# A block's output projection moved from between two attention layers into the end of the first layer's loop

**Profile.** The page is one execution under the profiler, slowest core; times in us unless marked ns, Lnnn a source line. Parts: engine busy times, 40 slices in busy tenths (PEclk is TensorE's granted clock), DMA queues, the critical chain, the costliest instruction groups (busy, mean ns, idle before and its releaser), DMA issues. The chain is left out here.

```text
span 646.1 us, 23455 instructions
## 1 busy us (share of the span) xinstructions
PE 599.3 (93%) x9051; PEld 516.4 (80%) x9051; DVE 518.7 (80%) x1576; ACT 420.8 (65%) x1144; POOL 283.7 (44%) x581
## 2 busy tenths in 40 slices
PE   4979999999999999999985899879999999999996
PEld 3769999999999999899975788757777777777774
DVE  5746888888888888888885876479999999999973
ACT  4738988888898889888882655335545455445432
POOL 4314535454543454454434341224555565555523
PEclk9999999999999999999995899879999999999999
DMA  8422122212211221121000000000000000000000
GB/s 232 147 74 49 46 53 59 57 44 56 59 48 41 60 59 49 48 60 48 19 8 18 2 1 2 1 2 10 10 10 10 10 18 11 9 11 9 11 18 16
DMA packets 46635, 24.09 MB, mean 37 GB/s; under 512 B 20860, under 2 KB 46016, under 8 KB 46528
## 3 DMA queue, kind: packets, MB, share of 16 engines
q1 hardware_dynamic: 46464, 22.62, 13.2%
q0 software_dynamic: 64, 0.00, 0.0%
HBM read 20.51 MB, written 2.10 MB: 35 GB/s over the span
## 5 line engine op out<-in xcount | busy, mean ns | idle before, releaser
L729 ACT ACTIVATE PR<-SC,neg_max 128x257 f32<-128x257 f32 x256 | 128.3, 511 | 0.0
L769 DVE TENSOR_SCALAR_CACHE_REDUCE SC<-pb 128x257 f32<-128x257 f32 x256 | 98.1, 421 | 24.6 <-PE pb L863 24.4
L863 PE MATMUL pb<-KR,QB 64*128 64x258 f32 x768 | 81.9, 303 | 0.6 <-PEq L307 0.5
L660 POOL COPY PL<-PR 128x4 f32<-128x4 f32 x64 | 12.4, 193 | 155.7 <-ACT PR L729 155.7
L775 DVE COPY PTs<-pb 128x512 f32<-128x512 f32 x64 | 44.3, 692 | 28.6 <-PE pb L876 28.2
L876 PE MATMUL pb<-ident,PR 64*128 64x64 f32 x1024 | 58.1, 228 | 4.0 <-ACT PTs L736 1.4
L863 PEld LDWEIGHTS pb<-KR,QB 64*128 64x128 f32 x768 | 60.6, 189 | 1.1 <-issue 1.0
L1536 ACT ACTIVATE weighted<-pb,gw 128x256 f32<-128x256 f32 x64 | 26.8, 472 | 51.9 <-PE pb L965 51.9
L233 PE MATMUL pb<-KVh,TR 64*128 64x256 f32 x512 | 57.2, 293 | 0.0
L965 PE MATMUL pb<-W2h,HTh 128*128 128x512 f32 x128 | 55.2, 431 | 0.3 <-ACT weighted L1536 0.2
L170 ACT ACTIVATE KR<-pb,bk 128x512 fp32r<-128x512 f32 x64 | 40.6, 686 | 18.5 <-PE pb L223 18.5
(11 more groups left out here) (247 smaller groups left out, 1886.7 us busy)
## 6 DMA issues: line engine op xcount, KB each, us to landing
CXl<-in_ctx_dram SPq DMA_DIRECT2D x64, 128.0 KB, 2.7
CXh<-in_ctx_dram SPq DMA_DIRECT2D x64, 64.0 KB, 2.8
X<-in_x_dram SPq DMA_DIRECT2D x4, 512.0 KB, 4.4
OT<-in_L_ffn_w_dram SPq DMA_DIRECT2D x16, 128.0 KB, 2.1
out_dram<-X SPq DMA_DIRECT2D x16, 128.0 KB, 1.7
QT<-n_L_ffn_w_shared_in_dram SPq DMA_DIRECT2D x1, 512.0 KB, 7.1
QT<-in_L_ffn_w_shared_dram SPq DMA_DIRECT2D x1, 512.0 KB, 7.2
wqraw<-in_L_xattn_Wq_dram SPq DMA_DIRECT2D x1, 256.0 KB, 4.2
```

The costliest lines, as they stand in the source:

```text
L729: nc.scalar.activation(PR[k][:, g, :], SC[k][:, g, :], ACT.Exp, bias=neg_max[k][:, g:g + 1], scale=-1.0, accum_out=sums[par][:, g, k:k + 1 ...
L769: nc.vector.tensor_scalar(SC[k][:, g, :], psS[r][:, 0:S], -CLAMP, CLAMP, ALU.max, ALU.min, accum_out=neg_max[k][:, g:g + 1]).then_inc(clip ...
L863: last = nc.tensor.matmul(psS[h][:, 0:SP_], q, KR[k][ROWS[h], c, kb, x, :], start=m == 0, stop=m == 2)
```

**Old kernel.**

| what | value |
|---|---|
| median of three runs | 647.09 us |
| the profiled execution's own time | 647.86 us |
| its span in the trace | 646.1 us |
| busy: TensorE matmul / VectorE / ScalarE / GpSimd | 599.3 / 518.7 / 420.8 / 283.7 us |
| pair loop (cross attention) ends | about 347.2 us after the span's start |
| keys' remainder (L180, VectorE), 64 of them, mean | 743 ns |
| middle: split of one block's heads, high part (L1182, ScalarE), two instructions | 1.34 us |
| middle: one evacuation of a query projection (L1193, ScalarE) | 0.69 us |

**Reference program.**

```python
x = x + xattn(layernorm(x), ctx)   # 16 heads, 257 context rows of 192 per sequence; then @ Wo + bo
x = x + attn(layernorm(x))         # 16 heads, causal with decay, 32 tokens; then @ Wo.T + bo
x = x + ffn(x)                     # shared expert and 8 routed experts, top 2 by a softmax gate
```

**Patch.** Three things are changed. The first block's heads are split in the last pair step but one (where no context is left to split), its out projection is done in the last pair step (where no keys are left), and its residual, statistics and deviation at the loop's end; these use the cross attention's own query buffers. The middle is written out block by block instead of in a device loop, starts with the weight transposes (in PSUM banks 6, 7, 0, 1) and the first block's normalisation, splits weights in another order, and does the second block's out projection behind the first two of the first block's six projections. And in every pair step VectorE's remainder of the next keys' first half moves behind the next scores' clip and the context's remainder.

```diff
 # VectorE, every pair step
-                        if before(p, NP - 1):
-                            keys_lo(dve, p + 1, 1 - j, 0)
                         clip(a + 1, 1, 0)
                         if before(p, NP - 2):
                             context_lo(dve, p + 2, j, 0)
+                        if p == NP - 2:
+                            heads_lo_first(0)
                         if before(p, NP - 1):
+                            keys_lo(dve, p + 1, 1 - j, 0)
                             keys_lo(dve, p + 1, 1 - j, 1)
                         if j == 1 and i == NG - 1:
                             finish_scale(i - 1)
                         clip(a + 1, 1, 1)
...
+                        if p == NP - 2:
+                            heads_lo_first(1)
...
                     over_pairs(dve, step)
+                    for t in range(2):
+                        residual_first(t)
                     weights(B - 2, 0)
+                    for t in range(2, 4):
+                        residual_first(t)
                     reciprocals(NP - 1, 1, NG)
+                    for t in range(4):
+                        statistics(dve, 0, t)
                     weights(B - 1, 1)
                     finish_first(NG - 1)
+                    averages(dve, 0)
 # ScalarE, last pair step but one: heads_hi_first(0) behind the first exponential, heads_hi_first(1) behind the fourth
+                    def heads_hi_first(c):
...
+                        nc.scalar.activation(QTh[:, c, 0:BW].rearrange("p (t n) -> p t n", n=P), OT[:, 0:4, c, :], ACT.Identity,
+                                             bias=bcol[:, 0, c:c + 1]).then_inc(o_hi, 1)
+                    def heads_lo_first(c):
+
+                        dve.wait_ge(o_hi, c + 1)
+                        nc.vector.scalar_tensor_tensor(QTl[:, c, 0:BW].rearrange("p (t n) -> p t n", n=P), OT[:, 0:4, c, :], bcol[:, 0, c:c + 1],
+                                                       QTh[:, c, 0:BW].bitcast(f32).rearrange("p (t n) -> p t n", n=P),
+                                                       ALU.add, ALU.subtract).then_inc(o_lo, 1)
+                    def residual_first(t):
+
+                        dve.wait_ge(y_done, t // 2 * 2 + 2)
+                        nc.vector.tensor_tensor(X[:, t:t + 1, :], psK[t // 2][:, t % 2 * D:t % 2 * D + D].unsqueeze(1), X[:, t:t + 1, :],
+                                                ALU.add).then_inc(x1_ready, 1)
 # TensorE, last pair step
+                    def project_first(h):
+
+                        if h == 0:
+                            pe.wait_ge(k_lo, NP * 2)
+                            pe.wait_ge(o_lo, 2)
+                        for t in range(2 * h, 2 * h + 2):
+                            ts = slice(P * t, P * t + P)
+                            o = psK[h][:, t % 2 * D:t % 2 * D + D]
+                            split_mm(o, [((QTh[:, c, ts], QTl[:, c, ts]), (XWOh[:, c, :], XWOl[:, c, :])) for c in range(DC)]).then_inc(y_done, 1)
                         scores(a, 0, p, j, 0)
                         if more:
                             keys(pe, p + 1, 1 - j, 0)
+                        else:
+                            project_first(0)
...
                             transpose_weights(a - 2, 0, 1)
                         if more:
                             keys(pe, p + 1, 1 - j, 1)
+                        else:
+                            project_first(1)
 # middle
-                    with eng.Fori(1, NB - 1) as k:
+                    for k in range(1, NB - 1):
                         step(k, False, False)
 # middle, ScalarE
-                    split_o(0)
-                    split_o(1)
-                    for k in range(4):
+                    def split_w(k):
                         act.wait_ge(awt_done, k + 1)
-                        nc.scalar.activation(AWh[:, k], pb[:, 4 + k, :]...
+                        nc.scalar.activation(AWh[:, k], pb[:, TURN[k], :]...
                     def step(k, first, last):
                         if not last and not first:
                             split_o(k + 1)
                         if first:
-                            act.wait_ge(ws_in, 16)
...
+                            split_wi(0)
+                            split_w(0)
+                            split_w(1)
...
                         for c in range(DC):
                             act.wait_ge(tr_done, k * 2 + c + 1)
...
+                        if first:
+                            split_wi(1)
+                            split_w(2)
+                            split_w(3)
+                            split_o(1)
 # middle, VectorE, first block: splits 0 and 1 of the weights behind the normalisation; split_o(1) behind splits 2, 3 and WIl
 # middle, TensorE
                     def step(k, first, last):
-                        pe.wait_ge(o_lo, k * 2 + 2)
-                        for t in range(4):
...
                         if first:
                             turn_weights()
-                        if last:
...
+                        elif k == 1:
+                            project(0, range(2))
+                            pe.wait_ge(aw_lo, 4)
+                            project_out(1)
+                            project(0, range(2, 6))
+                        else:
+                            project_out(k)
...
                         for c in range(DC):
-                            if first:
-                                pe.wait_ge(aw_lo, c + 1)
-                            else:
+                            if not first:
                                 pe.wait_ge(tr_lo, k * 2 + c - 1)
```

More of the change, by code:

```diff
@@ L81, in apart, with statistics, averages, deviations @@
             eng.nop(nofuse=True)
+        NB = 4
+        BW = TOK // NB
+        st, mv = sb("st", [P, 4, 6]), sb("mv", [P, 4, 2])
+        ve, rs = sb("ve", [P, 4]), sb("rs", [P, 4])
+        o_hi, o_lo, y_done, x1_ready, st_ready, mv_ready, ve_ready, rs_ready = (sem("a_" + n) for n in (
+            "o_hi", "o_lo", "y_done", "x1_ready", "st_ready", "mv_ready", "ve_ready", "rs_ready"))
+        def statistics(dve, k, t):
+            dve.wait_ge(x1_ready, k * 4 + t + 1)
+            apart(dve)
+            nc.vector.bn_stats(st[:, t, :], X[:, bass.ds(k * 4 + t, 1), :].rearrange("p a n -> p (a n)")).then_inc(st_ready, 1)
+        def averages(dve, k):
+            for t in range(4):
+                dve.wait_ge(st_ready, k * 4 + t + 1)
+                apart(dve)
+                nc.vector.bn_aggr(mv[:, t, :], st[:, t, :]).then_inc(mv_ready, 1)
+        def deviations(pool, k):
+            pool.wait_ge(mv_ready, k * 4 + 4)
+            apart(pool)
+            nc.gpsimd.tensor_scalar(ve[:], mv[:, :, 1], EPS, None, ALU.add).then_inc(ve_ready, 1)
+            pool.wait_ge(ve_ready, k + 1)
+            nc.gpsimd.tensor_tensor(rs[:], ve[:], minus_half[:, 0:4], ALU.pow).then_inc(rs_ready, 1)
+        def split_mm(o, pairs, start=True, stop=True):
+            n = len(pairs)
+            for a, (lhs, rhs) in enumerate(pairs):
+                for m, (p, q) in enumerate(((0, 0), (0, 1), (1, 0))):
+                    last = nc.tensor.matmul(o, lhs[p], rhs[q], start=start and (a, m) == (0, 0), stop=stop and (a, m) == (n - 1, 2))
+            return last
         cross = ExitStack()
@@ L710, in _ @@
                     spread(NG - 1)
+                    deviations(pool, 0)
                 @block.scalar
@@ L730, in exponentials @@
                                                  accum_out=sums[par][:, g, k:k + 1]).then_inc(exp_done, 1)
+                    def heads_hi_first(c):
+                        if c == 0:
+                            act.wait_ge(raw_in, 16 * RAW_LOADS)
+                            act.wait_ge(scaled, 4)
+                            act.wait_ge(q_ready, 16)
+                        nc.scalar.activation(QTh[:, c, 0:BW].rearrange("p (t n) -> p t n", n=P), OT[:, 0:4, c, :], ACT.Identity,
+                                             bias=bcol[:, 0, c:c + 1]).then_inc(o_hi, 1)
                     def weights(b, k, kts):
@@ L750, in step @@
                             context_hi(act, p + 2, j, 0)
+                        if p == NP - 2:
+                            heads_hi_first(0)
                         exponentials(a, 0, p, j, (1, 2, 3))
@@ L753, in step @@
                             context_hi(act, p + 2, j, 1)
+                        if p == NP - 2:
+                            heads_hi_first(1)
                         exponentials(a + 1, 1, p, j, (0, 1))
@@ L958, in perceiver_kernel @@
         V = OT[:].rearrange("p t c n -> p t (c n)")
[L960 to L966, removed]
         KB = [sb(f"KB{k}", [P, DC, G, HG, T]) for k in range(2)]
@@ L1139, in normalised @@
             nc.vector.tensor_scalar(xn2[:].unsqueeze(1), X[:, bass.ds(u, 1), :], mv2[:, 0:1], rs2[:], ALU.subtract, ALU.mult).then_inc(F["xn_ready"], 1)
-        NB = 4
-        BW = TOK // NB
         blk = ExitStack()
```

(76 more changed lines are left out.)

**Forecast.** TensorE was taken as nearly always busy within the pair loop, waiting for chains of splits at its end and in the middle; 647.1 - 4.5 + 0.9 + 1.0 + 0.1 = 644.6 us, 8 times in 10 between 641.3 and 648.3.

**Outcome.** The kernel needs nearly the same time, 0.25% more.

The changed kernel takes 649.83 us (median of 18 runs, 648.18 to 651.64), the kernel before beside it 647.95 us: a ratio of 1.0025, 95% interval 1.0016 to 1.0034. It is a little slower. The profiled execution, 648.18 us with a span of 645.3, was the fastest of the 18, so the time is read from the medians and the trace only for where time went.

A forecast was written before the change was run, and what follows sets the result against it.

The forecast's parts named there:

- The middle: From the pair loop's end to the second block's transposes: 21.8 us in place of 26.3, a gain of 4.5.
- The single new wait: In the middle: 2.1 us, as ScalarE splits the third block's heads, then evacuates the first query projection.
- The wait for the second block's heads: In the middle: 2.0 us of waiting for the split of the second block's heads.
- The separate 0.9 us: Middle: lost clock after the idle stretches gives back about 0.9 us of the gain.
- Keys' remainder behind the context's: Pair loop: second clip about 0.4 us later, using up TensorE's slack at the next scores; 0.1 us over all steps.
- strongest way to the other side: Pair loop: the later clip holds up TensorE 0.15 us in each of 30 steps, 4.5 us, ending at 649.1 us.
- The last two steps: Last pair step: moved projection needs 2.9 us of TensorE; about 1.9 hides, 1.0 lengthens the loop's end.

**Why the prediction was right or wrong.**

The prediction was 644.6 us, a gain of 2.5 us with a range of 641.3 to 648.3; measured were 649.83 us against 647.95, a ratio of 1.0025 (1.0016 to 1.0034). Set against the 647.09 that the prediction started from, that ratio gives 648.7. The main cause of the loss is the keys' order in the pair loop: with that order alone put back the changed kernel took 648.13 us, against 650.14 with it and 648.09 of the kernel before on the same chip. The change is then neither faster nor slower (0.9995, 0.9980 to 1.0011). So the order explains the loss, and 2.0 of the 4.1 us between the forecast gain and the measured loss of 1.6; the rest is in the last steps, in the written-out middle and in a part that stays open.

**The middle: right.** Predicted was 21.8 us from the last heads to the second block's transposes in place of 26.3; three executions took 21.7 to 22.0, against 25.7 to 26.8 before. The single new wait was forecast at 2.1 us and is 2.09: ScalarE splits the third block's heads before it empties the query projection's bank. The wait for the second block's heads was forecast at 2.0 us and is 1.38. The separate 0.9 us, which the sum counts as a loss by the clock, was not needed: TensorE ran at half clock from 346.0 to 356.2 us and at full clock from there to 424, while before it had half clock again from 360.6 to 364.0. That is not sure in every execution: with the keys' order put back the stage took 23.0 us, with half clock from 366.0 to 369.4.

**Keys' remainder behind the context's: wrong, and the step that failed.** The prediction saw that the move starts the context's remainder no earlier and the next clip about 0.4 us later, and then said that this "uses up TensorE's slack at the next scores but, I think, hardly more: 0.1 us over all steps". It looked at one kind of step. In every second one VectorE does a transpose and a product for the heads (0.43 us each) between the step's last clip and the next step's first; there the first clip comes 0.30 us later (0.66 us behind ScalarE's copy of the values, with which a step begins, in place of 0.36) and TensorE's second scores 0.15 us later (1.57 in place of 1.42). In the other steps the first clip comes 0.04 us later (0.40) and the second scores no later (1.42). The steps with the transpose take 9.45 us in place of 9.33, and the 29 steps 272.7 in place of 270.95: 1.76 us. The prediction had named this as its strongest way to the other side, at 0.15 us in each of 30 steps; it was 0.12 in every other. VectorE takes its work in order, so the clip waited behind the keys though its scores were there. The Trainium skill says so of VectorE's queue (TensorE: Matmul & The Clock Gate, Architectural detail: "ACT/DVE are strict FIFO"); the trace agrees: in one step of the change the scores end at 295.58 us and the clip starts at 296.01, where the 1.40 us of the keys end, and before it started 0.04 us behind its scores.

**The last two steps: too small.** The moved out projection was forecast to need 2.9 us of TensorE, 1.9 of them in its idling, so that 1.0 us was put down. It took 3.1 us, and TensorE's idling there had been 1.74 us (0.83 and 0.91). With the keys' order put back, TensorE needed 4.96 us from the last step's first scores to the transposes behind the projection, in place of 3.38 before: 1.6 us more. These two steps and the loop's end together were all the same only 0.75 us longer, 25.2 us against 24.45, and that was luck: 32 of the loop's last products ran at full clock (0.65 us), and before at half clock (1.08). In the change they ran at half clock too, and the two steps and the end took 26.5 us, 2.1 more than before. There VectorE also waits 0.65 us for the first half of the moved heads ahead of the keys, which hold up the clip, and TensorE waits 0.65 us for that clip. The parts were priced one by one, without what stands in one queue behind the other.

**Not in the sum: the middle written out.** The loop over two blocks became straight code, and the prediction gave that no term. Alone in the kernel before it cost a ratio of 1.0014 (1.0001 to 1.0027; 649.13 us against 648.09). Two parts of it are seen in every kernel that has it and in none that has the loop: 2.3 to 2.7 us on average outside the span of the instructions in place of 1.73, and about 0.5 us in the tile loop, of unchanged source, where single steps take 14.0 us in place of 13.8. The Trainium skill (Runtime: NRT & Kernel Launch, Instruction fetch mechanics) says that branching breaks the sequential prefetch of instructions, and that this is one reason why kernels prefer full unrolling where possible; in the middle itself the traces do not contradict it, 25.5 and 25.6 us written out against 25.7 in the execution before where the clock fell alike, but the whole was slower, and the measurement decides. Where the time outside the span is spent no trace shows.

The sum with measured terms is -4.4 (middle) + 1.8 (29 steps) + 2.1 (last steps) + 0.5 (tile loop) + 0.9 (outside the span) = +0.9 us; measured are +1.6 us by the ratio (1.0 to 2.2). It leaves out the stage between the middle and the tile loop, 47.5 us in the change and 48.6 on average before (49.1, 49.1 and 47.7), where the difference is one of the clock; with it the sum is -0.2 us, and 1.8 us stay open. Three traces of each kernel do not settle it: on average those of the change span 0.9 us less than those before (646.0 against 646.9), while over all the runs beside each other the change spans 1.2 us more (647.5 in 12 runs against 646.3 in 35). Executions of one kernel scatter by more: the first pair step of the kernel before took 11.55, 13.20 and 13.46 us in three of them, and the rest 592.1 to 595.2.

**What to carry to other kernels.**

Work that is moved back in an in-order queue delays all that stands behind it; follow the last of these to the engine that is full, in every kind of step the loop has, not in one. Two moves into the same queue have to be costed together. And code written out where a loop stood is a change of its own, to be timed by itself. A stage's length in a single trace is to be read with the granted clock beside it.

**What the runs showed of the hardware.**

- Straight code in place of a device loop of two passes: time outside the span 2.34 us on average (2.01 to 3.30), with the loop 1.73 (1.67 to 1.78). It scatters by over 1 us in one kind of program and by 0.1 in the other.
- Writing the loop out also lengthened three steps of a later loop whose source was unchanged, by 0.16 to 0.2 us each, the same three in every execution; by what way no trace shows.
- The kernel before, on one chip and at the same mean granted clock of 0.975, had spans of 644.5 to 647.4 us.
- In the change TensorE fell to half clock (1.2 GHz) before the first 32 of the loop's last products, behind idling of 0.55 and 1.37 us; with the keys' order put back it fell after them, though the idling ahead of them was 0.56 and 1.38 us. The same products took 1.08 us and 0.65 us.
